# Two-layer relational graph convolution: steps of five gathered tiles against one block of 128 nodes, rows scaled by ACT on the way out of the ring

## The diff under test

A step is now a pack of five tiles (640 edges) against one window of 128 nodes: 313 packs and 98 windows give 411 steps, rounded up to 416 for each layer in 52 turns of 8 steps. ACT makes five scaled copies in a step, DVE one one-hot of 128x640, PE five matmuls that accumulate in one bank, and DVE one add. Four steps have buffers. At most 20 gathers are under way, in groups of 10, and the tables of keys, counts and steps are laid out by packs. The ring keeps its 100 tiles.

```diff
-    BATCHES = -(-(TILES + WINDOWS - 1) // BATCH)
+    PACK = 5
+    TURNS = -(-(PACKS + WINDOWS - 1) // TURN)
-    FLIGHT = 10
-    GROUP = 5
+    FLIGHT = 20
+    GROUP = 10
+    HOTS = 4
...
-                    s.activation(rows[0:R, u % 2 * BATCH + k, :], ring[0:R, bass.ds(v[2 * k + 1], P)], ACT.Copy,
-                                 scale=relnorm[0:R, 1, bass.ds(b * BATCH + k, 1)]).then_inc(L.weighted, 1)
+                        if not isinstance(i, int) or u >= HOTS:
+                            act.wait_ge(L.scattered, i * TURN + u + 3 - HOTS)
+                    of_turn = relnorm[0:R, 1, :, bass.ds(i * TURN, TURN)]
+                    pack = ring[0:R, bass.ds(v[2 * u + 1], PACK * P)]
+                    for k in range(PACK):
+                        last = s.activation(rows[0:R, u % HOTS * PACK + k, :], pack[:, k * P:(k + 1) * P], ACT.Copy,
+                                            scale=of_turn[:, k, u:u + 1])
+                    last.then_inc(L.taken, 1)
...
+            def scatter(L, i):
+                for u in range(TURN):
+                    pe.wait_ge(L.onehots, i * TURN + u + 1)
+                    pe.wait_ge(L.taken, i * TURN + u + 1)
+                    for k in range(PACK):
+                        at = u % HOTS * PACK + k
+                        last = t.matmul(bank[u % HOTS][:, 0:P], rows[0:R, at, :], onehot[0:R, at, :],
+                                        start=(k == 0), stop=(k == PACK - 1))
+                    last.then_inc(L.scattered, 1)
...
+            def match(L, i, u):
+                hot = onehot[0:R, u % HOTS * PACK:(u % HOTS + 1) * PACK, :]
+                of_turn = relnorm[0:R, :, :, bass.ds(i * TURN, TURN)]
+                keys = of_turn[:, 0, :, u:u + 1].to_broadcast([R, PACK, P])
+                v.tensor_tensor(hot, seg_psum[0:R].unsqueeze(1).to_broadcast([R, PACK, P]), keys,
                                 ALU.is_equal).then_inc(L.onehots, 1)
+            def add_step(L, at, u, col):
+                dve.wait_ge(L.scattered, at + 1)
+                dve.wait_ge(L.added, at + 1)
                 to = aggT[:, bass.ds(col, WIN)]
+                v.tensor_tensor(to, to, bank[u % HOTS][:, 0:P], ALU.add).then_inc(L.added, 1)
...
+                    if first:
+                        match(L, i, 0)
+                        dve.wait_ge(L.agg_ready, CHUNKS)
+                        cols = columns(0, TURN - 1)
+                    else:
+                        cols = columns(i * TURN - 1, TURN)
+                    for u in range(first, TURN):
+                        match(L, i, u)
+                        add_step(L, i * TURN + u, (u - 1) % HOTS, cols[u - first])
```

More of the change, by code:

```diff
@@ L25, in build @@
     assert TAIL
+    PACK = 5
+    PACK_EDGES = PACK * R
+    PACKS = -(-TILES // PACK)
+    FULL_PACKS = E // PACK_EDGES
+    assert FULL_PACKS == PACKS - 1
+    PAD = PACKS * PACK_EDGES - E
     WIN = P
     WINDOWS = -(-N // WIN)
-    BATCH = 8
-    BATCHES = -(-(TILES + WINDOWS - 1) // BATCH)
-    GROUPS = -(-BATCHES * BATCH // P)
+    TURN = 8
+    TURNS = -(-(PACKS + WINDOWS - 1) // TURN)
+    STEPS = TURNS * TURN
+    GROUPS = -(-STEPS // P)
     RING = 100
     HALF = RING // 2
-    FLIGHT = 10
-    GROUP = 5
+    FLIGHT = 20
+    GROUP = 10
     LAG = RING - FLIGHT
+    IN_RING = RING // PACK
+    assert RING % PACK == 0
     ROUNDS = TILES // RING
     REST = TILES - ROUNDS * RING
-    assert REST and ROUNDS >= 4 and HALF % FLIGHT == 0
+    assert REST and ROUNDS >= 4 and HALF % GROUP == 0 and GROUP % PACK == 0
     ROWS = 125
@@ L41, in build @@
     assert ROWS * COLS == E
-    TROWS = -(-TILES // P)
-    TLAST = TILES - (TROWS - 1) * P
+    TROWS = -(-PACKS // P)
+    TLAST = PACKS - (TROWS - 1) * P
     CH = 512
@@ L48, in build @@
     BIG = 100000.0
-    assert max(TILES, GROUPS * P) <= COUNT_BITS
+    assert max(PACKS, STEPS + 1) <= COUNT_BITS
     NODE_TILES = -(-N // P)
     STAGES = 6
-    UNROLL = 6
+    HOTS = 4
+    assert TURN % HOTS == 0
     def width(c):
@@ L84, in build @@
         ring = sb("ring", [P, RING * P])
-        relnorm = sb("relnorm", [P, 2, GROUPS * P])
+        relnorm = sb("relnorm", [P, 2, PACK, STEPS])
         W = sb("W", [P, LAYERS, RELS * H])
-        onehot = sb("onehot", [P, 2 * BATCH, P])
-        S = sb("S", [P, 2, BATCH * P])
-        rows = sb("rows", [P, 2 * BATCH, P])
+        onehot = sb("onehot", [P, HOTS * PACK, P])
+        S = sb("S", [P, 2, 8 * P])
+        rows = sb("rows", [P, HOTS * PACK, P])
+        misc = rows
         idx_rest = sb("idx_rest", [P, REST], I32)
-        iota = rows[:, 0:SPAN, :].rearrange("p k c -> p (k c)")
+        iota = misc[:, 0:SPAN, :].rearrange("p k c -> p (k c)")
         seg_order = sb("seg_order", [P, P])
         ident = sb("ident", [P, P])
-        ones = rows[:, SPAN, :]
-        compB = rows[:, SPAN + 1, 0:LAYERS * RELS * BASES]
+        ones = misc[:, SPAN, :]
+        compB = misc[:, SPAN + 1, 0:LAYERS * RELS * BASES]
         part = sb("part", [P, 1])
@@ L114, in build @@
         first_last = sb("first_last", [P, 4])
-        ends = rows[:, SPAN + 2, 0:2 * RELS]
-        bounds = rows[:, SPAN + 2, 2 * RELS:6 * RELS]
-        init = rows[:, SPAN + 2, 6 * RELS:8 * RELS]
+        ends = misc[:, SPAN + 2, 0:2 * RELS]
+        bounds = misc[:, SPAN + 2, 2 * RELS:6 * RELS]
+        init = misc[:, SPAN + 2, 6 * RELS:8 * RELS]
         NB = 8
@@ L162, in build @@
         runT = spare[0:RELS, at + 4 * P:at + 8 * P].rearrange("p (k c) -> p k c", k=4)
-        assert at + 8 * P <= 2 * GROUPS * P
-        basis_sb = onehot[:, :, :].rearrange("p (l b) o -> p l b o", l=LAYERS)
+        assert at + 8 * P <= 2 * PACK * STEPS
+        basis_sb = onehot[:, 0:LAYERS * BASES, :].rearrange("p (l b) o -> p l b o", l=LAYERS)
         x_in = S[:, :, :].rearrange("p a (b c) -> p (a b) c", b=2)
         rows_out = x_in
[L167 to L170, removed]
+        pair_in = aggT[:, 0:GROUPS * 2 * PACK_EDGES].rearrange("p (b t s) -> p b t s", b=GROUPS, t=2)
+        assert GROUPS * 2 * PACK_EDGES <= N - 2 * COLS
+        assert 2 * PAD == PACK * P
+        pad_row = misc[0:1, SPAN + 3:SPAN + 8, :].rearrange("a k c -> a (k c)").rearrange("a (h c) -> a h c", h=2)
+        final_x = onehot[:, 0:16, :].rearrange("p (a b) o -> p a (b o)", a=4)
         iota_done, const_done = sem("iota_done"), sem("const_done")
@@ L228, in stores, with over_turns @@
             return sum(moves(c) for c in range(k, upto, 4))
[L230 to L239, removed]
+        def over_turns(eng, body):
+            body(0)
+            with eng.Fori(1, TURNS) as i:
+                body(i)
         def by_pool(L, c):
@@ L263, in tiles_of, with steps_of @@
             return range(c * (CH // P), min(NODE_TILES, (c + 1) * (CH // P)))
+        def steps_of(g):
+            return min(P, STEPS - g * P)
+        table_parts = [(g, half, lo, hi) for g in range(GROUPS) for half in range(2) for lo, hi in ((0, 3), (3, PACK))]
         T_BANKS = ((4, 5, 6, 7), (0, 1, 2, 3, 4, 5))
@@ L311, in _ @@
             with nc.allow_non_contiguous_dma(reason="tables by step"):
-                g.dma_start(tile_step[OFF0:OFF0 + TROWS * P, :].rearrange("(t j) a -> t (j a)", j=P), sched_i[:]
+                g.dma_start(pack_step.rearrange("(t j) a -> t (j a)", j=P), sched_i[:]
                             ).then_inc(tables_out, 16)
-                g.dma_start(step_tile.rearrange("(g p) c -> p g c", p=P), stile[:]).then_inc(tables_out, 16)
+                g.dma_start(step_pack.rearrange("(g p) c -> p g c", p=P), stile[:]).then_inc(tables_out, 16)
                 g.dma_start(step_col.rearrange("(g p) a -> p (g a)", p=P), scol[:]).then_inc(tables_out, 16)
             pool.wait_ge(pairs_ready, 1)
-            for half, (of_tiles, of_edges) in enumerate(((keys, key), (counts, count))):
-                flat = of_tiles.rearrange("t k -> (t k)")
+            for half, (of_packs, of_edges) in enumerate(((keys, key), (counts, count))):
+                flat = of_packs.rearrange("t k -> (t k)")
                 g.dma_start(flat[0:E].rearrange("(p c) -> p c", p=ROWS), of_edges).then_inc(pairs_out, 16)
@@ L325, in _ @@
                     pool.wait_ge(pair_got[k % 2], 32 * (k // 2))
-                for half, of_tiles in enumerate((keys, counts)):
-                    g.indirect_dma_start(out=pair_in[:, k, half], out_offset=None, in_=of_tiles,
+                for half, of_packs in enumerate((keys, counts)):
+                    g.indirect_dma_start(out=pair_in[:, k, half], out_offset=None, in_=of_packs,
                                          in_offset=bass.IndirectOffsetOnAxis(ap=idxg[:, k:k + 1], axis=0)
@@ L420, in store_products, with done_by @@
                                  stage[0:w.stop - w.start, i % STAGES, :]).then_inc(L.stored[i % STAGES], 16)
[L422 to L435, removed]
+            def done_by(first, n):
+                return nc.values_load_multi_w_load_instructions(
```

(131 more changed lines are left out.)

34 lines of the change are left out of this document (13 added, 21 removed).

## The computation

```python
def _rgcn_conv(x, src, dst, et, basis, comp, root, bias):
    W = jnp.einsum('rb,bio->rio', comp, basis)
    xw = jnp.einsum('ni,rio->nro', x, W)
    msgs = xw[src, et]
    seg = dst * N_REL + et
    summed = jax.ops.segment_sum(msgs, seg, num_segments=N_NODES * N_REL)
    cnt = jax.ops.segment_sum(jnp.ones((msgs.shape[0],), x.dtype), seg, num_segments=N_NODES * N_REL)
    mean = summed / jnp.maximum(cnt, 1.0)[:, None]
    agg = mean.reshape(N_NODES, N_REL, HIDDEN).sum(axis=1)
    return agg + x @ root + bias
...
for l in range(N_LAYERS):
    h_new = jax.nn.relu(_rgcn_conv(h, src, dst, edge_type, basis[l], comp[l], root[l], bias[l]))
    h = h_new + h
...
x = _layernorm(x + h)
```

## Baseline

| what | before |
| --- | --- |
| median of three runs | 5390.83 us |
| the profiled execution: its own time, its span | 5359.87 us, 5357.6 us |
| mean granted TensorE clock | 0.578 of full speed |
| POOL gathers, L332, ring<-products,idx | x3000, 943 ns each |
| PE scatter matmul records, L713 (two for each step) | x6656, 432 ns each |
| ACT scaled copies, L548 | x3328, 389 ns each |
| DVE one-hot for four steps, L878 | x832, 689 ns each |
| DVE add, L888 | x3328, 286 ns each |
| share of the span that each was busy | PE 41%, DVE 31%, ACT 26%, POOL 56% |

### Its profile

How to read it: one execution, slowest core, us unless ns; L and a number is a source line. 1 busy time by engine, 2 the same in 40 slices (tenths; PEclk the granted TensorE clock), 3 DMA queues, 4 the chain that set the end, 5 groups by cost and what they waited for, 6 DMA issues and landing times. The chain is left out here.

```text
span 5357.6 us, 53285 instructions
## 1 busy us (share of the span) xinstructions
PE 2190.3 (41%) x8413; PEld 1718.2 (32%) x8413; DVE 1661.1 (31%) x4647; ACT 1419.7 (26%) x4065; POOL 3016.7 (56%) x3194
## 2 busy tenths in 40 slices
PE   7823333333333333333596133333333333333336
PEld 4412323233332333333442123323333223333236
DVE  6402323233332333332420123323333223333236
ACT  5612222222222222222364122222222222222225
POOL 0355666666666666666204666666666666666652
PEclk9956555555555555555597555555555555555557
DMA  7711111111111111111064111111111111111113
GB/s 220 285 40 39 45 43 43 43 45 45 45 43 44 43 45 44 46 44 44 21 254 158 44 43 44 43 44 44 44 44 44 42 44 44 44 44 44 44 38 96
DMA packets 180986, 337.44 MB, mean 63 GB/s; under 512 B 64632, under 2 KB 104616, under 8 KB 180932
## 3 DMA queue, kind: packets, MB, share of 16 engines
q0 software_dynamic: 101488, 209.20, 15.3%
q1 hardware_dynamic: 53472, 114.78, 5.9%
q10 hardware_dynamic: 25972, 12.87, 0.9%
HBM read 225.40 MB, written 111.23 MB: 63 GB/s over the span
## 5 line engine op out<-in xcount | busy, mean ns | idle before, releaser
L332 POOL DMA_INDIRECT ring<-products,idx x3000 | 2830.1, 943 | 1959.0 <-issue 952.9
L713 PE MATMUL bank<-onehot,rows 128*128 128x128 f32 x6656 | 1678.1, 432 | 2993.6 <-DVE onehot L878 2209.0
L713 PEld LDWEIGHTS bank<-onehot,rows 128*128 128x128 f32 x6656 | 1445.2, 320 | 3226.9 <-DVE onehot L878 2300.4
L548 ACT ACTIVATE rows<-ring,relnorm 128x128 f32 x3328 | 1047.0, 389 | 3598.9 <-remote 2229.2
L888 DVE TENSOR_TENSOR aggT<-aggT,bank 128x128 f32 x3328 | 951.8, 286 | 1872.2 <-issue 1320.8
L878 DVE TENSOR_TENSOR onehot<-bank,relnorm 128x512 f32<-128x512 f32 x832 | 573.0, 689 | 1569.5 <-issue 1506.6
L623 PE MATMUL bank<-W,hT 128*128 128x512 f32 (+1 forms) x784 | 344.2, 598 | 12.1 <-ACT ring L503 6.9
L503 ACT ACTIVATE ring<-bank 128x512 f32<-128x512 f32 x392 | 233.2, 597 | 129.8 <-PE bank L623 114.7
L623 PEld LDWEIGHTS bank<-W,hT 128*128 128x128 f32 (+1 forms) x784 | 148.5, 192 | 193.5 <-issue 182.3
L332 POOL DMA_INDIRECT ring<-products,idx_rest x126 | 118.9, 943 | 67.3 <-issue 40.9
L610 PE MATMUL bank<-onehot,relnorm 128*128 128x128 f32 x256 | 50.3, 351 | 100.4 <-issue 88.1
(11 more groups left out here) (119 smaller groups left out, 433.7 us busy)
## 6 DMA issues: line engine op xcount, KB each, us to landing
products<-ring SPq DMA_DIRECT2D x194, 512.0 KB, 2.6
ring<-products,idx POOLq DMA_INDIRECT x3000
S<-x ACTq DMA_DIRECT2D x24, 256.0 KB, 4.4
onehot<-x ACTq DMA_DIRECT2D x24, 256.0 KB, 3.9
out<-S SPq DMA_DIRECT2D x24, 256.0 KB, 3.4
ring<-products,idx_rest POOLq DMA_INDIRECT x126
idx<-idxT SPq DMA_DIRECT2D x60, 25.0 KB
onehot<-basis SPq DMA_DIRECT2D x2, 512.0 KB, 6.2
```

The lines of the kernel that those rows point to most:

```text
L332: g.indirect_dma_start(out=ring[0:R, slot * P:(slot + 1) * P], out_offset=None, in_=products[L.n], in_offset=bass.IndirectOffsetOnAxis(ap= ...
L548: s.activation(rows[0:R, u % 2 * BATCH + k, :], ring[0:R, bass.ds(v[2 * k + 1], P)], ACT.Copy, scale=relnorm[0:R, 1, bass.ds(b * BATCH + k ...
L713: last = t.matmul(bank[2 * (u % PB) + k // 4][:, k % 4 * P:(k % 4 + 1) * P], rows[0:R, at, :], onehot[0:R, at, :], start=True, stop=True)
```

## On the chip

Change in run time: +3.2%.

The kernel became slower: 5563.2 us median (5548.58 to 5582.6) against 5386.31 us for the kernel before in the same comparison, a ratio of 1.0325 with a 95% interval of 1.0304 to 1.0346, some 177 us. Forecast were 4660 us.

The account below looks back on a forecast made before the run. POOL's gathers were to become the bound at 2010 us a layer, plus 30 us to work off; savings of 337 us (layer 0) and 384 us (layer 1) gave 5391 - 721 = 4670 us, shaded to 4660, range 4560 to 4790.

Parts of the forecast that it names:

- cut that to a quarter: Register loads, waits and adds of the consumers: 416 steps a layer in place of 1,664.
- 2010 us a layer: POOL's gathers left alone: 1.286 us a tile (0.944 a gather, 0.34 between two) for 1,563 tiles.
- the gain of 721 us: Whole kernel: 337 us saved in layer 0 and 384 us in layer 1, taken from 5391 us.
- the steps and not the gathers set the pace before: Ring before the change: POOL stops at SP, which waits for ACT to take old tiles.
- One reading: Layer 0 before: last gather starts at 2511.5 us, adds go on to 2694.7, a full ring of 100 tiles left.
- a turn of eight steps would take 31 us: Consumers' turn: PE's matmuls 20.6 us plus an estimated 10 us of register loads not fully hidden.
- The 10 us of register loads: Estimated register loads in a turn of eight steps that PE doesn't fully hide.
- the way to slower that it named: Buffers don't overlap: 7.0 us a step, 2912 us a layer, about 6,500 us; slower by over 0.5%: chance 0.03.
- so it becomes the bound: POOL needs 38.7 us for a turn, the consumers about 31 us, so POOL sets the pace.
- POOL's 38.7 us: POOL's time for the gathers of one turn of eight steps: 2010/52.
- 66 us after the last gather of layer 0 in place of 30: End of layer 0: the gathers are worked off 30 us later, at 2358 us in place of 2694.7.
- the 75 us of stalling at the layer's start: Layer 0: gathers start at 243.2 us and stall about 75 us on the full ring until tables are ready.

## Afterwards

### Why the prediction was wrong

The prediction took the steps to be slowed by their own overhead (register loads, waits, adds), cut that to a quarter, and let the gathers become the bound at 2010 us a layer: 4660 us. Measured were 5563.2 us. The main cause is that a step is many times slower while gathers run beside it (15.0 us, against 2.13 us without them), so POOL went on waiting for the steps, and the gain of 721 us never came. That the kernel even lost 177 us is for the greater part due to the larger flight (at most 20 gathers under way, in groups of 10): with the 10 in groups of 5 of before alone put back it took 5441.4 us. Point by point:

- That the steps and not the gathers set the pace before: right. In both kernels POOL's pauses end with SP, and SP waits for ACT to take tiles: 657.9 of 1400 us before the change, 1061.2 after it. One reading was off: at 2511.5 us only the loop's last gather starts, 63 more run to 2604.0 us, and the adds went on for 91 us after the last of all, not for 183.
- That a turn of eight steps would take 31 us with its work overlapped: right as the steps' own price, even too high, and beside the point. With all gathers after the first 100 tiles of a layer left out, a step took 2.13 us, a turn 17 us, and the kernel 2559 us. The 10 us of register loads in this term came from no row; a turn's loads take 1.13 + 3.72 us on DVE and 1.06 + 1.99 us on ACT (medians). Nor is the way to slower that it named, a chain of 7.0 us a step because the four buffers don't overlap, what happened: without gathers the engines' work does overlap.
- "so it becomes the bound", said of POOL: this step failed. It set the steps' pace, 31 us a turn, beside POOL's 38.7 us as if the two didn't touch, and had no term for steps that are slower while gathers run. Counted from 5 us after the gathers resume, a step took 15.0 us in place of 2.13 us. Eight such steps are 120 us against 38.7 us of gathers, so the ring fills, POOL stops, and the steps catch up while it stands still. The trace before had the sign of it: its steps took 1432.0/762 = 1.88 us beside gathers, counted in the same way, and 0.76 us after the last gather, and the steps came in bursts around POOL's stops. The prediction read the waits as overhead of the steps.
- That at most 20 gathers are under way, in groups of 10, has no term in the sum, as if it were neutral: wrong, and this is the larger part of the loss. Putting back 10 in groups of 5 alone gave 122 of the 177 us (5441.4 us). SP lets POOL go on only when ACT has taken a whole group; with ten tiles a pause took 9.0 us in layer 0 in place of 4.7 us before, and 6.9 us with the groups of five put back. The runs of gathers between pauses grew to 32 us on average from 20 us (26 us with the groups of five), and a third of their time lay beyond 20 us after a restart, where hardly a step gets through (0.23 tiles per us, in the first 10 us 1.63). The number of gathers under way, the size of the group, and the landed tiles that ACT may leave in the ring (80 in place of 90, `RING - FLIGHT`) weren't changed apart.
- The rest, some 46 us in its own comparison (ratio 1.0084), goes with the steps of five and what came with them, not with the flight. They do run faster without gathers: a tile took 0.76 x 1664/1563 = 0.81 us before and takes 2.13 x 416/1563 = 0.57 us now. But a layer has 2,080 multiplied tiles in place of 1,664, since a pack that crosses a window's edge is multiplied whole for each window, and weight loads and matmuls count beside gathers: with two of the five tiles multiplied, a step beside gathers took 7.2 us in place of 15.0 and the kernel 5175 us. A rival was not tried: DVE now makes the one-hot of a step only behind the add of the step two before, so a late release soon stops PE too, while the kernel before added the results of a whole batch earlier. How the 46 us split was not measured.
- What the title names beside the steps of five, that ACT scales each tile as it copies, was not new: the kernel before did so too. The copies cost something: with one of five left in, the kernel took 5389 us in place of 5563 us.
- Two small terms were off and count for little beside a miss of 903 us: the adds went on for 66 us after the last gather of layer 0 in place of 30, and the 75 us of stalling at the layer's start came from no row; the longest wait of POOL for SP in 400 to 2500 us was 52.7 us before and 58.2 after.

In the kernel after, what delays the steps is seen in the trace as a late release, not as a long matmul: one recorded as ended at 1504.50 us released its add at 1527.40 us. The Trainium skill, "Perfetto Trace Analysis", section "Summary: the profiler window per engine type", says that TensorE's reported end is estimated and that the propagation of semaphores is hidden from the profile; the trace agrees so far as the record of PE shows none of these 22.9 us. Whether the matmul itself ended late or only its signal did can't be told from it. Nor is PE the only engine: in the kernel before, 654 of DVE's 3,755 register, branch and semaphore instructions in 450 to 2400 us took 600 ns or more with a median of 46 ns, now none; with the change the delay is gone from DVE and shows at PE's release, and with two of five tiles multiplied it showed on ACT (737 of 2,487).

Which part of a gather's issue or landing causes it stays open: the rows moved are not the cause, since gathers of 16 rows left the kernel at 5630 us (one execution). That the recording of instructions takes part is not excluded either, since each time here comes with a recorded span. The Trainium skill, "SBUF — State Buffer", section "Who interferes with whom", says of the ports of SBUF that a DMA never contends with a compute engine and that PE and ACT never wait on anyone; the run with few rows agrees that the transfers' bytes don't slow PE, while steps of 15.0 us beside gathers and 2.13 us without show that gathers slow them by another way, which no run here names.

### What to carry to other kernels

Where two stages run side by side, take each one's pace from a stretch in which the other runs, and once from a stretch in which it stands still; here the two differed sevenfold, and the durations of matmuls, copies and adds showed none of it. The register instructions did, in the trace before already: a median of 46 ns and a greatest value of 1398 ns. If a producer stops for a full ring, the block in which slots are handed back sets how long each stop is: a larger group for fewer waits made pauses longer and the runs between them too. Where another stage delays an engine's instructions, count them for each engine before merging steps: fewer adds took the delay off DVE, but a quarter more tiles were multiplied, and the kernel then waited for PE.

### What the runs showed of the hardware

- Indirect gathers from POOL delayed the other engines' steps by time since they resumed, not by bytes (gathers of 16 rows left the kernel at 5630 us): in the kernel after the pace in the first 10 us was 1.63 tiles per us and beyond 20 us 0.23, and it came back some microseconds after POOL's last issue (in one cycle, last issue at 1522.86 us, release at 1527.40 us).
- Beside gathers register, branch and semaphore instructions of DVE and ACT with medians of 46 to 74 ns took about 0.7 us: 654 of 3,755 on DVE in the kernel before, 737 of 2,487 on ACT with two of five tiles multiplied, and without gathers 16 of 2,948 on ACT and none of 1,848 on DVE.
- A gather of 16 rows was issued in 842 ns, one of 128 rows in 944 ns: an eighth of the rows saves 11% of POOL's time for it.
